# A fused two-layer transformer kernel: queries and keys scaled by VectorE, late clears moved, head weights loaded first, last product token-major, order refitted

## The edit

Queries and keys of batches 2 to 4 are normed by VectorE (GpSimd still takes the roots). GpSimd clears the second buffers of queries and keys, and K6[1], after its second root, not after and before its first. The sync queue loads the context first, then the head weights of the second cross attention (2 MB), then the other weights; the linear attention's weights get a semaphore of their own. The last product of the second cross attention takes the probabilities as the stationary operand, so that its result has tokens on the partitions: the transposes back and ScalarE's copy with the bias are gone, the bias is row 31 of VR (placed by DMA for each batch, against a row of ones in the probabilities), and VectorE adds the residual block by block. MERGE and BANK_OF are new strings.

```diff
@@ order of all steps (first lines of MERGE)
-    "rrrrrrrrrlrlwwrrurrrrllsssssuuuvssssssrrtttttsssupsptsttsttpuulllssslspptststtpwuuss"
+    "rrrrrrrrrlrwwrrlrrllrssusssruuuuuuuussusssttsrtttslssspptslttsrttssspllppsttststtvup"
...
@@ sync engine: loads
+            sp.dma_start(cx[:, :, :], ctx_1024[:, 0:P, :].rearrange("b p d -> p b d")
+                         ).then_inc(ctx_loaded, 16)
+            sp.dma_start(cxr[:, :, :], ctx_1024[:, P:C, :].rearrange("b p d -> p b d")
+                         ).then_inc(ctx_loaded, 16)
+            for dst, src in ((rq, L1_xattn_Wq), (rkv, L1_xattn_Wkv),
+                             (wp, L1_xattn_Wproj.rearrange("h e o -> e h o"))):
+                sp.dma_start(dst, src).then_inc(heads_loaded, 16)
             early = [
...
+            def context_rest(b):
+                drained(sp, (b, "Vr"))
+                sp.dma_start(VR[31:32, 0, :], L1_xattn_b_proj.rearrange("(o d) -> o d", o=1)
+                             ).then_inc(bias_placed, 16)
@@ GpSimd
             pool.wait_ge(first_zeros_ready, 1)
-            step(nc.gpsimd.memset(words(K6[1].rearrange("p b h t -> p (b h) t")), 0.0))
-            step(nc.gpsimd.memset(K6[1].rearrange("p b h t -> p (b h) t").bitcast(F32)[
-                :, :, 0:C // 2], TWO_ONES))
 
             def late_zeros():
-                pool.wait_ge(qk_normed, 1)
+                step(nc.gpsimd.memset(words(K6[1].rearrange("p b h t -> p (b h) t")), 0.0))
+                step(nc.gpsimd.memset(K6[1].rearrange("p b h t -> p (b h) t").bitcast(F32)[
+                    :, :, 0:C // 2], TWO_ONES))
...
@@ GpSimd, qk_norm
-                if b == 0:
+                if b == 1:
                     late_zeros()
-                    return
-                for w in range(2):
-                    for n in range(NB):
-                        last = nc.gpsimd.tensor_scalar(
-                            qkn[:, n, w, :], qkn[:, n, w, :], qkmoments[:, n, w, 0:1],
-                            qkrstd[:, n, w:w + 1], ALU.subtract, ALU.mult)
-                    last.then_inc(qk_normed, 1)
@@ GpSimd, pads of the probabilities
-                    nc.gpsimd.memset(XP, 0.0).then_inc(pads_ready, 1)
+                    step(nc.gpsimd.memset(XP, 0.0))
+                    nc.gpsimd.memset(XP[:, :, 4 * P + 31:4 * P + 32], 1.0).then_inc(pads_ready, 1)
@@ TensorE, setup_T
                 if n == 0:
-                    pe.wait_ge(early_loaded, 16 * N_EARLY)
+                    pe.wait_ge(ctx_loaded, 32)
...
                 if n == B:
-                    pe.wait_ge(late_zeros_ready, 1)
-                    pe.wait_ge(late_loaded, 16 * N_LATE)
+                    pe.wait_ge(heads_loaded, 16 * 3)
@@ TensorE, cross_out
-                    drained(pe, (b, "Vr"))
+                    pe.wait_ge(bias_placed, 16 * (b + 1))
                 key, of = (b, "XO", h, i), half_of(b, h)
                 to = fill(key)[:, 0:P]
                 for head in range(XH):
-                    mm(to, VM[:, head, :], of.XPT[:, head, :], start=head == 0, stop=False)
+                    mm(to, of.XPT[:, head, :], VM[:, head, :], start=head == 0, stop=False)
                 for g in range(2):
-                    last = mm(to, VR[:, g, :], of.XPR[:, g, :], start=False, stop=g == 1)
+                    last = mm(to, of.XPR[:, g, :], VR[:, g, :], start=False, stop=g == 1)
                 fills_(last, key)
-
-            def cross_out_T(b, h):
-                for i in range(2):
-                    drained(pe, (b, "XO", h, i))
-                transposes((b, "XOT", h), [(P * i, half_of(b, h).xoT[:, P * i:P * i + P])
-                                           for i in range(2)])
@@ ScalarE
-            def cross_out(b, h, i):
-                key = (b, "XO", h, i)
-                src = filled(act, key)[:, 0:P]
-                drains(nc.scalar.activation(half_of(b, h).xoT[:, P * i:P * i + P], src,
-                                            ACT.Identity, bias=col("bproj")), key)
...
-            load(late[0:FIRST_LATE])
+            load(early_, lw_loaded)
@@ VectorE, qk_norm
-                if b:
-                    return
-                dve.wait_ge(qk_rstd_ready, 1)
+                dve.wait_ge(qk_rstd_ready, b + 1)
...
+                for w in range(2 if b else 1):
+                    for n in range(NB):
+                        last = vec.tensor_scalar(
+                            qkn[:, n, w, :], qkn[:, n, w, :], qkmoments[:, n, w, 0:1],
+                            qkrstd[:, n, w:w + 1], ALU.subtract, ALU.mult)
+                    last.then_inc(qk_normed, 1)
@@ VectorE
+            def cross_out(b, h, i):
+                key, of = (b, "XO", h, i), half_of(b, h)
+                drains(vec.tensor_tensor(of.Y[:, i, :], filled(dve, key)[:, 0:P], of.X[4][:, i, :],
+                                         ALU.add), key)
```

More of the change, by code:

```diff
@@ L61 @@
             "wT", "wM", "x2T", "gate", "gT", "mb", "ex", "x3T", "lkq", "lv", "kp", "A", "KV", "lo",
-            "G", "Vm", "Vr", "x4T", "XS", "PT", "PR", "XO", "XOT", "x5T", "hid", "down")
+            "G", "Vm", "Vr", "x4T", "XS", "PT", "PR", "XO", "x5T", "hid", "down")
 REST_SHIFT, REST_SPAN = 0.0, 8.0
@@ L215, in rest_groups @@
                 yield [(b, "XO", h, u // 2 - 1)]
-    yield [(b, "XOT", h), (b, "ln", h, 4)]
+    yield [(b, "ln", h, 4)]
     yield [(b, "norm", h, 4)]
@@ new lines @@
+    "ssspptssttsttpuussswppwsttpusfsttfuusstsufssspprurffstsucrttsrcrrttsfccppptsttsrtpkt"
+    "skrpsspwlttlststptsssrlssppxtttpwslssfsskfttpsssptkssfpppssstksttpssfftppsscttpssspp"
+    "stpfsrfsttfsttrrccssspfprr0rstt01cps0ts0tt1ss1sptp10ttttxr0ps00r1ppt1tt0s10ss1v0tts0"
+    "0p10llrp0ssssp1llkktsttp00sss1f00sst111fp00ptt1100ps1f00011pp0sssf1000ps0f10fttt0110"
+    "ss0111ssp1w1p11ssc11pt0c01sstt11sttpp011psss001ftttf100sf11sssvppsxs0001tt1s11w0stt1"
+    "0p0c0tskk00011k1kssspp0ctt1011000ksk1ttt10pss10ss1000spspts00t1t0ttp01sskpp10sstptts"
@@ L347 @@
+    "s11f0ts1ppf01stt1100ss0pf00sspp001ttt00f1sfp1cppf00cpcttt10c1100100pp11ss1p1011ss001"
+    "1sf0sss1101s1tf100s10vstt1fx10tssp11ts1p1sss000t10p00pp10ts11s100stt1110ppp1ttt01101"
+    "p0pp01p0f01kkf101010kk1f00k21322110k21310k320032012213001100201332311211000113211320"
+    "00002131211033223100331302223311kkk2k3kk1k322332120323322232203021333322222333312132"
+    "230233123022323330022211333"
 )
 BANK_OF = (
-    "024613570246124602456740246023460462043620462064230164206420642301642306420624067246"
@@ L351 @@
[L351 to L356, removed]
@@ L357 @@
-    "124603672406734501623406254012637504126045124367051234675021436507214360752413065724"
-    "130567241307562431075624310576243105762413057624135076241350672413506724135067234150"
-    "673425016734250167342501673425017364250"
+    "024613570246027406234523014652046260246124602406204612406246042604523604264026042301"
+    "643064230642601452604264012367402560462306423064206423067450624026046520462506452063"
+    "402364206413602346025624502674012467042604762340625602450264501264301624026042706406"
@@ new lines @@
+    "245016723040624602641302642106724506432062450162476026410452631024567031246032453607"
+    "246502476501247620523470265407652063450624501672406723406234506245062354064201364023"
+    "460524367042670467203164570246702647025647012460124602764072364072640723406270143627"
+    "042167420145260145236701452614023675140264310672406532016420167420164572301624502641"
+    "264302461320145360423607413207634063274051362745013276450312647503126457031426570312"
+    "457063124576013245760132457362014573260145726031457263014572630145726301457263014725"
@@ L360 @@
+    "3061473250614732065471320654713"
 )
@@ L511, in build @@
         COL = {n: i for i, n in enumerate(
-            ("q_scale", "k_scale", "xbq", "xbk", "lbq", "lbk", "lbv", "bproj"))}
+            ("q_scale", "k_scale", "xbq", "xbk", "lbq", "lbk", "lbv"))}
         QS, XBQ, LESS_LB = 8, 9, 10
@@ L624, in build @@
                 of.gT = qkn[0:2 * E, 0, h, :]
-            of.X[5], of.xT[4], of.xT[5], of.xoT = of.X[3], of.xT[2], of.xT[3], of.xT[3]
+            of.X[5], of.xT[4], of.xT[5] = of.X[3], of.xT[2], of.xT[3]
             of.lexp, of.lpos, of.phi = [within(scratch, 2 * HS * i, 2, HS) for i in range(3)]
@@ L651, in build @@
         late_loaded = sem("late_loaded")
+        ctx_loaded = sem("ctx_loaded")
+        heads_loaded, lw_loaded = sem("heads_loaded"), sem("lw_loaded")
         zero_ready = sem("zero_ready")
@@ L673, in build @@
         cross_rows_ready = sem("cross_rows_ready")
+        bias_placed = sem("bias_placed")
         mparts_ready = sem("mparts_ready")
@@ L695, in build @@
         stored = [sem(f"stored{z}") for z in range(4)]
-        N_EARLY, N_LATE, FIRST_LATE = 18, 13, 7
+        N_EARLY, N_LATE = 15, 6
         finishes = [(b, at[0]) for b, what, *at in steps if what == "out"]
@@ L734, in _ @@
                         ).then_inc(scales_loaded, 16)
+            sp.dma_start(cx[:, :, :], ctx_1024[:, 0:P, :].rearrange("b p d -> p b d")
```

(46 more changed lines are left out.)

## The program it belongs to

```python
x = ln(x + L0_attn(x))        # 16 heads of 8, causal softmax; q and k are layer-normed, then scaled
x = ln(x + L0_xattn(x, ctx))  # 16 heads of 8, softmax over 154 context tokens
x = ln(x + L0_ffn(x))         # 8 experts, softmax gates, those under 0.1 dropped, renormed
x = ln(x + L1_attn(x))        # linear attention, phi = elu + 1, causal in chunks of 128
x = ln(x + L1_xattn(x, ctx))  # 8 heads of 128, softmax over 154 context tokens
x = ln(x + L1_ffn(x))         # silu(x wg) * (x wu), then wd; 384 hidden, integer weights / 127

# the two places that the change touches
def L0_attn(x):
    q, k, v = split(x @ W_qkv)
    q, k = layernorm(q, 1e-6) * q_scale, layernorm(k, 1e-6) * k_scale
    ...
def L1_xattn(x, ctx):
    q = einsum('bqd,dhe->bqhe', x, Wq)
    k, v = split(einsum('bkd,dhe->bkhe', ctx, Wkv))
    attn = softmax(einsum('bqhd,bkhd->bhqk', q, k) / sqrt(128))
    o = einsum('bhqk,bkhd->bqhd', attn, v)
    return einsum('bqhd,hdo->bqo', o, Wproj) + b_proj
```

## Where the time went without the edit

| | |
|---|---|
| median of 3 executions | 503.61 us (503.38 to 504.44) |
| profiled execution | 501.93 us |
| its span | 500.2 us |
| TensorE busy | 462.7 us (93%) |
| VectorE busy | 387.2 us (77%) |
| ScalarE busy | 355.3 us (71%) |
| GpSimd busy | 191.4 us (38%) |
| mean granted clock of TensorE | 0.974 |

### One profiled run, no edit

One profiled execution on the slowest core, in us unless ns is written; L12 is line 12 of the kernel. 1 busy time (PEld: TensorE's weight loads), 2 busy tenths in 40 slices (PEclk: granted clock), 3 DMA queues, 4 the chain that ended last, 5 costly groups with the idle time before them and its releaser, 6 DMA issues. The chain is left out here.

```text
span 500.2 us, 12427 instructions
## 1 busy us (share of the span) xinstructions
PE 462.7 (93%) x4432; PEld 309.6 (62%) x4432; DVE 387.2 (77%) x1125; ACT 355.3 (71%) x909; POOL 191.4 (38%) x362
## 2 busy tenths in 40 slices
PE   4468999899999999999999999999999899999994
PEld 2335667455545555666677566558764666896883
DVE  3579988888899999988879988757978677544564
ACT  3315777766668688897577788886767769969753
POOL 8760002470203452443123251434414538645433
PEclk9758999999999999999999999999999999999999
DMA  7380400031402110211000200030000000000001
GB/s 187 77 268 13 119 5 25 2 85 39 120 4 53 35 37 3 66 32 26 3 4 13 76 3 2 4 87 3 2 13 13 0 2 1 1 3 1 0 12 31
DMA packets 27320, 18.39 MB, mean 37 GB/s; under 512 B 8357, under 2 KB 26909, under 8 KB 27133
## 3 DMA queue, kind: packets, MB, share of 16 engines
q1 hardware_dynamic: 22221, 13.34, 10.5%
q10 hardware_dynamic: 5040, 4.27, 2.8%
HBM read 5.58 MB, written 1.05 MB: 13 GB/s over the span
## 5 line engine op out<-in xcount | busy, mean ns | idle before, releaser
L1526 ACT ACTIVATE EX<-psum 128x1024 f32<-128x1024 f32 (+1 forms) x128 | 117.6, 974 | 8.0 <-PE psum L1120 4.8
L1783 DVE TENSOR_REDUCE nmax<-psum 128x2 f32<-128x768 f32 (+1 forms) x96 | 77.3, 860 | 7.3 <-PE psum L1093 7.0
L1778 DVE TENSOR_REDUCE nmax<-psum 128x4 f32<-128x616 f32 (+1 forms) x80 | 67.9, 875 | 6.7 <-PE psum L1087 4.1
L1087 PE MATMUL psum<-K,Q 64*128 64x154 bf16 (+4 forms) x512 | 52.8, 276 | 6.2 <-DMA K<-parts 4.6
L998 POOL TENSOR_TENSOR GP<-REST,xrs 128x512 f32<-128x512 f32 (+1 forms) x48 | 32.8, 705 | 55.6 <-DVE xrs L2012 40.8
L1114 PE MATMUL psum<-Q,K 64*128 64x512 bf16 (+3 forms) x320 | 44.2, 317 | 3.2 <-DVE nmax L1778 1.3
L1609 ACT ACTIVATE REST<-psum,nxmax 128x154 f32<-128x154 f32 x96 | 36.3, 398 | 10.0 <-DVE nxmax L2007 9.0
L2007 DVE TENSOR_REDUCE nxmax<-psum 128x2 f32<-128x308 f32 x64 | 28.8, 470 | 16.4 <-PE psum L1353 15.7
L1431 ACT COPY pvraw<-psum 128x512 f32<-128x512 f32 x32 | 18.7, 585 | 31.1 <-PE psum L1146 21.1
L1146 PE MATMUL psum<-EX,V 128*32 128x256 f32 (+3 forms) x512 | 37.7, 435 | 0.0
L1087 PEld LDWEIGHTS psum<-K,Q 64*128 64x128 bf16 x512 | 21.3, 96 | 25.6 <-issue 18.5
(11 more groups left out here) (336 smaller groups left out, 1181.2 us busy)
## 6 DMA issues: line engine op xcount, KB each, us to landing
Q<-xparts SPq DMA_DIRECT2D x24, 128.0 KB
Q<-parts SPq DMA_DIRECT2D x21, 128.0 KB
K<-parts SPq DMA_DIRECT2D x21, 128.0 KB
X<-in_x SPq DMA_DIRECT2D x4, 256.0 KB, 3.2
Q<-in_L_xattn_Wkv ACTq DMA_DIRECT2D x1, 1024.0 KB, 6.4
K<-xkparts SPq DMA_DIRECT2D x24, 38.5 KB
out<-XB_rest SPq DMA_DIRECT2D x6, 128.0 KB, 1.8
ew<-in_L_ffn_expert_w ACTq DMA_DIRECT2D x1, 512.0 KB, 5.9
```

Source lines behind the costliest of these rows:

```text
L1087: last = mm(to[:, r, at:at + n], Q6[a][p, b % 2, 2 * g + jj, P * q:P * q + P], K6[a][p, b % 2, 2 * g + jj, 0:n], start=True, stop=bool(a))
L1526: drains(nc.scalar.activation(dst, src, ACT.Exp), key)
L1778: last = vec.tensor_reduce(nmax[:, :, :, q], src[:, :, 0:2 * n].rearrange("p r (j k) -> p r j k", j=2), AX.X, ALU.max, negate=True)
L1783: last = vec.tensor_reduce(nmax[:, :, jj, q], src[:, :, at:at + P * (q + 1)], AX.X, ALU.max, negate=True)
```

## Timing with the edit

Faster: a run takes 1.6% less time than it did.

| | before | after |
|---|---|---|
| median | 504.02 us (503.38 to 504.97) | 495.41 us (494.90 to 498.19) |
| ratio to before | | 0.9843, 95% interval 0.9806 to 0.9879 |
| profiled execution | 501.93 us | 498.19 us |
| its span | 500.2 us | 496.4 us |

The change took 8.6 us off by the medians. The two profiled executions are only 3.7 us apart: the one of before lies 2.1 us under its median and the one of after 2.8 us over its own. Terms of one or two microseconds can therefore not be read from the difference of the two spans.

The account below looks back on a forecast made before the run. The prediction took TensorE to set the time from 50 us to about 487 us. From 503.6 us it summed - 4.4 (transposes) + 1.5 (scalings) - 3.5 (start) - 1.0 (order) to 496.2 us, between 490.5 and 502.0 us.

Parts of the forecast that it names:

- The 16 transposes: Last product, two transposes in each of eight halves removed from TensorE, at 0.273 us each: 4.4 us less, nearly all on the path.
- The start: First 50 us: 3.5 us back of TensorE's 10.5 us of waits, by clearing later and loading head weights before the placements.
- The scalings on VectorE: 24 query and key scalings moved from GpSimd; sooner per batch, but more load on a busy VectorE: +1.5 us.
- the other side: VectorE limits between 50 and 200 us, its 8.2 us reach TensorE, the start wins nothing: 507.4 us; chance of slower 0.07.
- The refitted order: The rest of the step order, refitted, gives perhaps 1 us less.

## Review

### Why the time was right though two of its four terms were not

The kernel fell from 504.02 to 495.41 us, where 496.2 us was predicted. The sum came out by luck: only two of its four terms had about their size, neither for the reason given, and the errors of the two others cancelled. Going from the kernel before to the changed one a step at a time, with the scalings moved last, the medians give -0.8 us for the product, -4.5 us for the start, -4.3 us for the order behind the start and +0.9 us for the scalings. The prediction had -4.4, -3.5, -1.0 and +1.5 us.

**The main cause is the order of the steps together with the new start, not the transposes.** With the product alone the kernel took 503.31 us. With all the code changed but the scalings on GpSimd, and the old order behind the setup, it took 498.80 us, and with the new order 494.48 us: 8.8 us from these two, where the whole change gave 8.6 us.

**The 16 transposes: the step that failed.** The prediction priced each by its duration in the trace, 0.273 us, and so had 4.4 us. A duration runs from the start of one matrix product to its end, and the next begins before that. With a pair taken out the work behind it moved up by 0.22 us (from 1.18 to 0.96 us between the product ahead and the transposes behind), so eight pairs are worth 1.8 us; the whole product change gave 0.8 us (ratio 0.9983, 0.9962 to 1.0004, so it isn't clear of zero). The trace of the kernel before had it: five such transposes in a row took 0.71 us, not 5 x 0.273 = 1.37 us. What is missing of the 1.8 us went into the add of the residual, which the change puts on VectorE and which the prediction gave no price. VectorE stood 0.79 us for the product before one of these adds, a reciprocal behind it came 1.1 us late, and TensorE lost 0.75 us behind that; this is read from the traces, no run took the add back. The Trainium skill, page "TensorE: Matmul & The Clock Gate", section "Back-to-back issue gap", says that in a stream the spacing of matrix products is set by weight load and product together, pipelined; the trace agrees in that they overlap, with 0.11 us from one start to the next ((0.71 - 0.273) / 4) against 0.273 us of duration.

**The start: right in size, wrong in its reason.** The prediction gave 3.5 us back out of two waits of TensorE, 5.9 us for the scaled queries and 4.6 us before the first scores. They became 5.3 and 4.5 us, and with the product alone, whose start is the old one, they were 5.2 and 4.5 us: the new start gave nothing of them that the traces can tell. The clears ahead of GpSimd's first root had held it for 0.95 us (moments done at 13.23 us, root begun at 14.18 us; without them 13.45 and 13.61 us), a small part of the 5.9 us. The first scores of the changed kernel began at 30.5 us, between the 28.9 and 31.4 us of two kernels with the old start. The start was still worth 4.5 us with the scalings on GpSimd (503.31 to 498.80 us) and 5.7 us with them on VectorE (511.39 to 505.66 us). Two things are seen in the traces, and no run takes them apart. The 24 setup transposes of the head weights run from 36.7 to 41.6 us, around the first transposed maxima, while the kernel before does not have them in its first 45 us. And a collision is gone that the prediction had not looked for. The timeline of VectorE in the kernel before (start, duration, engine, line, operation, and in brackets the idle time before and who ended it):

```profile
92.39 3.24 DVE L1744 CAST xkparts<-left 128x154 bf16<-128x154 f32 x1
```

That of GpSimd in the kernel before:

```profile
92.02 3.51 POOL L981 MEMSET Q<- 128x4096 f32 x1 [1.53 <-PE psum L1206]
```

The same cast in the changed kernel:

```profile
95.37 0.24 DVE L1741 CAST xkparts<-left 128x154 bf16<-128x154 f32 x1
```

And the clear that it met, in the changed kernel:

```profile
95.75 3.51 POOL L987 MEMSET Q<- 128x4096 f32 x1 [7.20 <-PE psum L1215]
```

In the kernel before, the clear starts 0.37 us ahead of the cast, and the cast ends 0.1 us after the clear and takes 3.24 us. In the changed kernel the cast is over before the clear begins, and takes 0.24 us. In the kernel before, TensorE waited 2.26 us for the maxima that stand behind the cast:

```profile
98.10 0.22 PE L1155 MATMUL psum<-identb,mparts 128*80 128x128 bf16 x1 [2.26 <-DVE mparts L1801]
```

Its stretches from 95 us show it (stretch, its length, then busy us and instructions of TensorE's products, its weight loads, VectorE, ScalarE and GpSimd, then granted clock, DMA share, GB/s):

```profile
95.00:100.00 5.00, 2.74 (x35) 1.51 (x33) 4.79 (x22) 2.46 (x6) 1.73 (x2) 0.89 0.02 5
100.00:105.00 5.00, 5.00 (x48) 2.24 (x52) 3.55 (x8) 2.50 (x3) 4.53 (x5) 0.76 0.23 52
```

and not in the changed kernel's:

```profile
95.00:100.00 5.00, 5.00 (x72) 3.11 (x70) 4.57 (x13) 4.92 (x10) 4.25 (x2) 1.00 0.03 6
100.00:105.00 5.00, 5.00 (x72) 2.53 (x68) 4.50 (x18) 2.93 (x5) 3.39 (x6) 1.00 0.30 73
```

TensorE was busy for 2.74 of 5 us there, and its granted clock fell to 0.76 after it. The collision also stands in the two kernels with the old start (the product alone, and with it the scalings on VectorE), and in none of those with the new start. With the scalings on GpSimd and the old order behind the setup, the fifth and the sixth group of 32 products, ahead of the collision's place and behind it, begin like this; with the old start:

```profile
90.00 2.36 PE L1156 MATMUL psum<-EX,V 128*32 128x512 f32 x32
...
106.29 2.36 PE L1156 MATMUL psum<-EX,V 128*32 128x512 f32 x32
```

and with the new one:

```profile
88.57 2.36 PE L1162 MATMUL psum<-EX,V 128*32 128x512 f32 x32
...
102.68 2.36 PE L1162 MATMUL psum<-EX,V 128*32 128x512 f32 x32
```

The new start is 1.4 us ahead at the fifth and 3.6 us at the sixth, and 3.0 us at the eighth and in the spans (501.6 and 498.6 us). So these two traces put 2.2 us, the larger part of the gain, where the collision was. The steps around it are in part others, so that it was the collision is likely and not shown. The Trainium skill, page "SBUF — State Buffer", section "Who interferes with whom", says that a cast can run in a mode that needs the port pair shared with GpSimd, and that whichever instruction starts first keeps the pair until it is done; the trace agrees, in that the cast ended with the clear.

**The scalings on VectorE: a small cost in this order, a large one in the other.** The prediction reasoned from VectorE's load (44.6 of 50 us) and put +1.5 us on it, with the full 8.2 us as the way in which the time would end on the other side. Moved in the old order they cost 8.1 us (503.31 to 511.39 us), and with the new start 6.9 us (498.80 to 505.66 us); moved in the new order they cost 0.9 us (494.48 to 495.42 us), which isn't clear of zero. The load is the same in all three, so it doesn't set the cost by itself. VectorE takes its steps in program order. The old order has the third batch's scalings right behind the moments, so VectorE stood for 2.13 us (3.14 us with the new start) until GpSimd had the root, took 2.14 us for the scalings, and the maxima and splits for which TensorE waited came behind. TensorE waited 2.72 us (3.73 us), then ran at a granted clock of 0.50, and 32 products took 4.44 us (4.50 us) instead of 2.36 us. In the old order this is 5.8 us of the cost. Another 2.0 us come at the fourth batch, where VectorE waits for no root: the 2.14 us of scalings stand ahead of the gates of the experts, and TensorE waited 1.25 us for these. On GpSimd the scalings stand ahead of none of VectorE's steps. In the new order 7.3 us of other steps lie between the third batch's moments and scalings, the fourth batch's scalings come right behind the gates, and VectorE waits for nothing. That the scalings are done sooner, 2.1 us for eight instead of 6.2 to 6.8 us, bought nothing in either order.

**The refitted order: the step most undersized.** The prediction gave it 1.0 us, with no row behind the number. Behind the start it is worth 4.3 us with the scalings on GpSimd and 10.2 us with them on VectorE. The 5.9 us between the two are what it repairs of the scalings' move. Which of its exchanges make the 4.3 us was not tried, so its cause stays open. The traces with the scalings on GpSimd put 2.1 us of it between the fifth and the eighth group of 32 products, which lie 31.6 us apart in the old order (88.57 to 120.17 us) and 29.5 us in the new (86.19 to 115.69 us).

Against the runs, -4.4 us for the transposes was too much by 3.6 us, and -4.5 us for start and order together was too little by 4.3 us. That these two errors cancelled is luck.

### What to carry to other kernels

Price a matrix product or transpose that is taken out of a busy TensorE by the spacing of starts (here 0.11 us), not by the duration of one (0.273 us). When a step moves to another engine, look first at what it waits for and what stands behind it in that engine's program: here the same move cost 8.1 us in the old order, directly behind the moments or ahead of steps that TensorE waits for, and 0.9 us in an order that keeps it clear of both. By the traces, the add of the residual cost 0.75 us in the same way. A refit of the order is a term of its own, and it can be larger than every other edit.

### What the runs showed of the hardware

The cast of 128x154 from float to bfloat16 took 0.24 us alone and 3.24 us when GpSimd's clear of 128x4096 (3.51 us) had started 0.37 us earlier. A maximum over 128x1024 in PSUM that ran inside the same clear, in the changed kernel at 97.47 us, took 1.23 us, as at 106.21 us outside it.

A wait of TensorE can cost more than its length. After waits of 2.7 and 3.7 us the granted clock was 0.50 and 0.57 in the stretch of 5 us behind, and one group of 32 products took 2.1 us longer than at full clock. A wait of 1.58 us in the changed kernel left the granted clock at 1.00:

```profile
197.36 0.39 PE L1122 MATMUL psum<-Q,K 64*128 64x512 bf16 x2 [1.58 <-DMA Q<-mrows]
```

This wait for a placement by DMA is there in one of the two traces of the changed kernel and not in the other. They run within 0.1 us of each other up to 190 us, and their spans are 496.4 and 494.9 us.

The clock at the start differs between executions. The second batch's first four matrix products for queries, keys and values took 1.56 us in the profiled execution of the kernel before and 2.93 us in that with the product alone (granted clock 1.00 and 0.50 there), whose steps are the same up to there, and the first scores began at 28.9 and 31.4 us. The difference of 2.4 us is of the size of the spread between executions of one kernel (501.47 to 505.85 us for the kernel before); that it makes up that spread was not shown.
